# Fourth query group's transposes ahead of the keys' maximum, two edge sets moved from layer 2 to layer 1, and layer 0's softmax behind the second rows' norm

**Profile.** The page is one execution under the profiler, slowest core; times in us unless marked ns, Lnnn a source line. Parts: engine busy times, 40 slices in busy tenths (PEclk is TensorE's granted clock), DMA queues, the critical chain, the costliest instruction groups (busy, mean ns, idle before and its releaser), DMA issues.

```text
span 1743.1 us, 21842 instructions
## 1 busy us (share of the span) xinstructions
PE 1567.7 (90%) x6849; PEld 1207.3 (69%) x6849; DVE 1036.8 (59%) x2974; ACT 608.2 (35%) x1523; POOL 863.1 (50%) x892
## 2 busy tenths in 40 slices
PE   2787899999989999988898989897989899999998
PEld 1565677777767777767686777766767777874457
DVE  4986535444454455655676677765556666677541
ACT  6662533344333343322322323221331121146830
POOL 4306777777777774170345455567025465502310
PEclk9899999999999999999999999999999999999999
DMA  5101000000210002041222222223122222400002
GB/s 184 35 27 38 14 3 2 2 2 3 59 24 2 2 2 72 16 128 37 63 62 77 61 85 70 76 82 127 37 68 75 72 77 81 84 14 1 1 1 74
DMA packets 50258, 84.50 MB, mean 48 GB/s; under 512 B 21068, under 2 KB 34527, under 8 KB 49120
## 3 DMA queue, kind: packets, MB, share of 16 engines
q0 software_dynamic: 32656, 56.25, 11.7%
q1 hardware_dynamic: 17488, 26.86, 4.8%
HBM read 74.99 MB, written 8.07 MB: 48 GB/s over the span
## 4 chain that ended last, share of the span: by engine, by line
PE 77%; DVE 10%; ACT 4%; issue 4%; POOL 2%; DMA 1%; DVEq 1%; SPq 0%; ACTq 0%
PE P L1066 20%; PE P L1056 16%; PE P L1093 9%; PE P L936 8%; PE P L992 6%; PE P L962 4%; PE P L909 3%; PE P L1233 2%; PE P L1155 2%; PE P L1145 2%; DVE AGG L1625 2%; POOL MSG L866 2%; PE P L947 1%; PE P L987 1%; DVE ST L1422 1%
## 5 line engine op out<-in xcount | busy, mean ns | idle before, releaser
L866 POOL DMA_INDIRECT MSG<-support_rows,REC x416 | 402.2, 967 | 462.2 <-PE P L1093 339.0
L849 POOL DMA_INDIRECT edge_records<-REC x392 | 387.7, 989 | 123.3 <-issue 123.0
L1056 PE MATMUL P<-big,W 128*128 128x250 f32 (+1 forms) x1280 | 367.8, 436 | 13.5 <-ACT UT L1358 7.0
L1066 PE MATMUL P<-W,UT 128*125 128x256 f32 x1600 | 356.9, 380 | 0.4
L1066 PEld LDWEIGHTS P<-W,UT 128*125 128x125 f32 x1600 | 296.3, 188 | 48.3 <-issue 5.7
L1056 PEld LDWEIGHTS P<-big,W 128*128 128x128 f32 x1280 | 239.6, 193 | 107.5 <-issue 18.1
L1625 DVE TENSOR_TENSOR AGG<-P,AGG 125x256 f32 x416 | 176.3, 424 | 176.4 <-PE P L1093 159.6
L1358 ACT ACTIVATE UT<-P,COLS 128x375 f32<-128x375 f32 (+1 forms) x320 | 166.1, 522 | 278.2 <-PE P L1056 277.8
L1093 PE MATMUL P<-MSG,HOT 128*125 128x256 f32 x832 | 204.3, 389 | 33.1 <-DVE HOT L1598 11.7
L1250 ACT ACTIVATE big<-P,COLS 128x250 f32<-128x250 f32 (+1 forms) x240 | 110.4, 524 | 289.2 <-PE P L909 289.2
L1093 PEld LDWEIGHTS P<-MSG,HOT 128*125 128x125 f32 x832 | 154.9, 191 | 74.2 <-DVE HOT L1598 39.4
(11 more groups left out here) (236 smaller groups left out, 1816.6 us busy)
## 6 DMA issues: line engine op xcount, KB each, us to landing
W<-in_w SPq DMA_DIRECT2D x8, 1024.0 KB, 5.2
MSG<-support_rows,REC POOLq DMA_INDIRECT x416
edge_records<-REC POOLq DMA_INDIRECT x392, 2.1
AGG<-in_x SPq DMA_DIRECT2D x5, 625.0 KB
support_rows<-MSG SPq DMA_DIRECT2D x5, 625.0 KB
out<-X SPq DMA_DIRECT2D x6, 500.0 KB
WQK<-in_w_qk SPq DMA_DIRECT2D x8, 256.0 KB, 4.4
WVO<-in_w_vo SPq DMA_DIRECT2D x4, 512.0 KB, 3.4
```

The costliest lines, as they stand in the source:

```text
L849: pool.indirect_dma_start(rec_d, bass.IndirectOffsetOnAxis(ap=REC0[:, e, 3:4].bitcast(I32), axis=0), REC0[:, e, :], None).then_inc(sent[i] ...
L866: pool.indirect_dma_start(MSG[:, n % UNIT, :], None, sup_d, bass.IndirectOffsetOnAxis(ap=REC3[:, n, 0:1].bitcast(I32), axis=0)).then_inc(s ...
L1056: mm = pe.matmul(WIDE[n % 2][:, 0:tiles * T], W1[:, k, j * 128:(j + 1) * 128], KX[g % 2][:, k, off * T:(off + tiles) * T], start=(k == 0), ...
L1066: mm = pe.matmul(bank[0:T, i * D:(i + 1) * D], UT[h][:, j, at], W2[:, j, :], start=(j == 0), stop=(j == FB - 1))
```

**Starting point.**

| what | value |
|---|---|
| time, median of 3 (lowest to highest) | 1741.93 us (1741.71 to 1747.82) |
| profiled execution, its span | 1745.19 us, 1743.1 us |
| TensorE busy | 1567.7 us (90%) |
| VectorE, GpSimd, ScalarE busy | 59%, 50%, 35% |
| chain that ended last | TensorE 77%, VectorE 10%, ScalarE 4% |
| 20 attend products of group 3 in layer 1 | 4.48 us |
| gathers of edge rows on GpSimd | 416, mean 967 ns |

**Task.**

```python
xn = layernorm(x)                                        # x: 3125 rows x 256
x = x + segment_sum((xn @ W)[src] * w, dst) + mix(xn)    # 50000 edges
x = x + ffn(layernorm(x))                                # slice attention
# mix: 4 layers, 8 heads of 32
for i in range(4):
    h = layernorm(x, g1, b1)
    q = softmax(heads(h @ Wq) * s, axis=-1)    # over the 32 columns of a head
    k = softmax(heads(h @ Wk) * s, axis=-2)    # over the 3125 rows
    x = x + (q @ (k.T @ heads(h @ Wv))) @ Wo + bo
    h = layernorm(x, g2, b2)
    x = x + gelu(h @ W1 + b1) @ W2 + b2
```

**Patch.** Three edits in the list of steps; no instruction is added or taken away. In the turns (1, 1) and (2, 1) `turned_q(l, 3)`, three steps of transposes, stands ahead of the last two up steps and of the keys' maximum and exponential, and no longer behind them. Of 104 edge sets, layer 1's group 3 has 4 and not 3, its group 4 10 and not 9, and layer 2's group 4 10 and not 12. In layer 0 `soften(0, 1)` comes after `calc_c(0, 1)`, the norm of the second batch of rows, and no longer before it.

```diff
 def head(l):
-    return attended(l, 0) + [("calc_c", l, 0)] + attends(l, 1) + [("EDGES",)] + joins(l, 1) + (
-        [("soften", 0, 1)] if l == 0 else []) + [("calc_c", l, 1)] + normed_c(l, 0) + [("bias", l, 0)]
+    return attended(l, 0) + [("calc_c", l, 0)] + attends(l, 1) + [("EDGES",)] + joins(l, 1) + [("calc_c", l, 1)] + (
+        [("soften", 0, 1)] if l == 0 else []) + normed_c(l, 0) + [("bias", l, 0)]
...
         if not last:
             s += queries(n, a) + [("slot", 2)]
+        s += turned_q(l, 3) if l and g == 1 else []
         s += slotted(ups(l, g, 1, 2), 10, 6) + [("kmax", n, a), ("kexp", n, a)]
-        s += turned_q(l, 3) if l and g == 1 else []
         if not last:
             s += [("qexp", n, a)]
...
-TURN_SETS = {(1, 3): 3, (1, 4): 9, (2, 0): 7, **{(2, g): 12 for g in range(1, NG)}, (3, 0): 7, **{(3, g): 10 for g in range(1, NG - 1)}}
+TURN_SETS = {(1, 3): 4, (1, 4): 10, (2, 0): 7, **{(2, g): 12 for g in range(1, NG - 1)}, (2, 4): 10, (3, 0): 7,
+             **{(3, g): 10 for g in range(1, NG - 1)}}
```

**After the run.** Change in run time: -0.35%.

| | before | changed |
|---|---|---|
| median (lowest to highest) | 1742.32 us (1738.2 to 1753.22) | 1740.78 us (1735.47 to 1742.46) |
| executions | 20 | 20 |
| profiled execution, its span | 1745.19 us, 1743.1 us | 1738.14 us, 1736.1 us |

The ratio is 0.9965, 95% interval 0.9951 to 0.9979; 0.35% of 1742 us is 6.1 us. The ratio is the better measure here. The times of each kernel fall into two clusters (before 11 from 1738.2 to 1742.4 us and 9 from 1747.5 to 1753.2 us, changed 7 from 1735.5 to 1738.1 us and 13 from 1740.7 to 1742.5 us), each median lies at the rim of a cluster, and so the medians are only 1.5 us apart where the means are 5.3 us apart. The forecast was 1728.3 us, 13.6 us less than before.

What follows compares the result with a forecast made beforehand. The prediction took TensorE, busy for 90% of the span, to bound the kernel. Gains of 9.5 us (transposes), 3.5 us (edge sets) and 0.6 us (layer 0's softmax) summed to 13.6 us, so 1728.3 us, between 1723.0 and 1735.0 us.

Steps and rivals of the forecast that it cites:

- the stalls looked at: TensorE's waits at the fourth query group's transposes, 3.29 us in layer 1 and 5.44 us in layer 2, and 0.79 us in layer 0.
- The fourth group's transposes ahead of the maximum: Layers 1 and 2: transposes put ahead of the last gelu products find ScalarE free; 3.2 and 6.4 us gained, about 9.5 us.
- The edge sets: Last groups: layer 2 loses two sets (-10.6 us), layer 1 gains one (+5.3), its fourth group one (+1.8); net about -3.5 us.
- Layer 0's softmax: Layer 0, softmax behind the second rows' norm: TensorE's 0.79 us wait goes, 0.2 us may come back; about -0.6 us.
- The counter-case: Layer 1's tenth set stalls on its gather, attend products meet VectorE's joins: about 1743 us; within 0.5% had chance 0.13.
- The sum: Whole kernel: 9.5 + 3.5 + 0.6 = 13.6 us gained, so 1728.3 us; faster by over 0.5% had chance 0.85.

Runs made afterwards that it cites:

- the repeat: The changed kernel as it is, executed again beside the one with the shorter scatter on the same chip: median 1737.19 us, ratio 0.9948 of before.

**Why the prediction was wrong.**

The forecast was 13.6 us of gain (1728.3 us, range 1723.0 to 1735.0); measured were 0.35%, 6.1 us, in one set of runs and 0.52%, 9.1 us, in another. The direction was right, the size was not.

**Main cause: a wait in turn (1, 3) that takes the earlier gain back.** Turn (l, g) is the work on group g of layer l, both counted from 0. The edge records that GpSimd scatters to DRAM and reads back land at their own time, and VectorE's first one-hot matrices wait for them in front of the norm that TensorE needs next. In both profiles of the changed kernel the records landed at about 673 us, VectorE waited 4.4 us, TensorE 4.9 us, and with the slow products after it the turn took 7.0 us more than before (70.70 for 63.72 us). Before, they landed at about 663 us, and neither engine waited. With 28 of the 392 scatters left out and all else as changed, the records landed some 37 us earlier, the turn took 63.67 us, and the kernel took 1729.8 us against 1737.2 us for the changed kernel on the same chip. With the waiting step moved behind the norm the changed kernel took 0.9914 of before's time and not 0.9965 or, in the repeat, 0.9948.

The wait is not all the change's doing. That the records landed 10 us later belongs to the execution and not to the order of steps, as said under what stays open; such an execution would cost the kernel before some 2 us there too, by an estimate. By the same estimate some 5 of the 7.0 us are lost by the change.

Step by step:

- *TensorE bounds the kernel, so a change of order pays where it stands idle.* Right for the stalls looked at. What failed is the step from there to the end: the stretch behind the stalls was said to have slack and their terms were taken as gained in full, as if nothing later had a clock of its own. That stretch was looked at for 7 us only. The first meeting point with another engine came some 90 us later: before the change VectorE reached the records 3.0 us after their landing, so of any gain ahead of it only 3.0 us were free even with an early landing; with a late one not even layer 1's 2.9 us were.
- *The fourth group's transposes ahead of the maximum, 3.2 and 6.4 us (9.6, which the sum took as 9.5).* Right. Alone they gave 2.9 and 7.1 us, and the kernel with them alone took 0.992 of before. Of the 7.1 us, 5.0 are the stall itself (5.44 to 0.40 us), 1.8 a wait for an edge set in front of it, and 1.4 the 20 attend products, which had run slowly behind it (5.84 for 4.48 us); 1.1 go back to the new wait for a join. Together with the moved sets layer 2's part was 4.8 us.
- *The edge sets (each four chunks of gathered edges, dealt out to the turns), 3.5 us.* Mis-sized. Two sets fewer in layer 2's last group gave 9.4 to 11.1 us (10.6 forecast), the tenth set in layer 1 cost 5.7 to 6.4 us (5.3 forecast), the fourth one 1.7 us (1.8 forecast): net 2.0 us in the changed kernel. Overlooked was that every later set comes at another point of GpSimd's row of gathers. A pause of 2.23 us ahead of the 114th gather now falls in front of the last set ahead of turn (2, 1)'s attend products. With it go 2.3 us in that turn, and 4.6 us in the execution with the sets alone; this is read from the traces, no run moved the pause by itself. The sets alone gave a ratio of 0.9991 (0.9966 to 1.0016).
- *Layer 0's softmax, 0.6 us.* The wait of 0.79 us went. From layer 0's first attend products to the next the old order took 54.63 to 55.10 us in four profiles and the new one 54.42 to 54.79 us in four: some 0.3 us, too little to be seen in the times.
- *The counter-case* named joins behind the maximum and a stall of the tenth set. Both exist. The join costs 1.12 us. In the turn with the tenth set TensorE waits 3.65 and 3.03 us for gathered rows, where before it waited once, 2.85 us; but the set's price, 5.7 us, is near the forecast 5.3 us. Neither is what made the forecast miss.
- *The sum, 13.6 us.* The touched stages gave 9.7 us without the record wait and 2.7 us with it. That the measured gain is larger, and that the kernel with the shorter scatter came out near the forecast (15.0 us by the ratio), is in part luck: 4.6 us come from behind the last attend products, where TensorE ran slowly in the profile before and not in the changed kernel's, and no term of the forecast was for that.

By the page TensorE: Matmul & The Clock Gate of the Trainium skill, section "What's actually happening", the array's clock falls to 1.2 GHz when TensorE has been idle and returns to 2.4 GHz with work. The trace agrees. The changed kernel's stretches around the wait (us, TensorE busy, granted clock, DMA share, GB/s):

```profile
670.00:676.00 6.00, 5.51 (x17) 1.00 0.40 155
676.00:681.50 5.50, 0.86 (x4) 0.72 0.34 111
681.50:686.00 4.50, 4.50 (x11) 0.59 0.19 58
686.00:692.00 6.00, 6.00 (x33) 1.00 0.16 45
```

After 4.87 us of idling the granted clock is 0.59, near the lower level, which is 0.5, and 8 products take 4.53 us where 2.69 us is usual: a wait of 4.87 us cost 7.0 us.

By the page DMA: Bandwidth & Descriptors of the Trainium skill, section "SWDGE vs HWDGE vs iDMA", the descriptors of transfers issued from GpSimd are written by code that runs on GpSimd. The length of the scatter would then be GpSimd's own work and not depend on TensorE's order. The traces agree: 392 scatters of 0.96 us at the median with 0.30 us between them took 512 to 517 us from the first to the read back, with TensorE's order changed or not.

What stays open: the front of the kernel is early (layer 0's attend products at 160.8 to 161.3 us) or late (164.9 to 166.1 us), in profiles of either order of steps. With the late front the scatter starts 5 to 7 us later and takes 4 us longer (517 for 512 to 513 us), and the records land near 673 and not near 663 us. The granted clock of the first 200 us was 0.91 in the four late ones and 0.94 to 0.96 in the four early ones; what decides it was not tried, nor how often each comes in executions without a profile. All that moves the changed kernel's loss between 0.7 us (as with the transposes alone and an early landing; the changed kernel itself has no profile with one) and 7.0 us, and a late landing would cost the kernel before some 2 us as well, by an estimate: VectorE would come at 666.1 + 4.2 = 670.3 us, with the records at 672.3 us. Open as well is why the stretch from the last attend products to the end took 240.64 to 243.62 us in the three profiles with the old numbers of edge sets and 238.89 to 239.06 us in the five with the new ones; no run shows that the sets are the reason.

**What to carry to other kernels.**

A gain on the bounding engine reaches the end only if every later meeting point with a chain of its own length (here a scatter of 500 us on an engine that is busy half the time) has slack for it: look for the first step that waits for such a chain, and read its slack in the trace before the change. A wait for such a chain is best put behind the work of its engine that others need: moving one step behind the norm was worth 0.3 to 0.5% here. And a step in a row of transfers is not free to move: all later ones shift with it, and a pause may then fall where it hurts.

**What the runs showed of the hardware.**

- GpSimd's row of 416 indirect gathers has a pause of 2.23 to 2.40 us that nothing in the profile explains, against the usual 0.30 us. It stands ahead of the 114th gather in all eight profiles. With the old numbers of edge sets a second one (2.28 to 2.31 us) stands ahead of the 226th, 112 gathers on; with the new ones only 0.64 us are left there. Ten to twelve of the 392 scatters take 1.5 to 2.2 us and not 0.96 us.
- Executions differ by 4 to 5 us already at layer 0's first attend products, up to which all the kernels do the same steps, and by 4 us in a stretch of layer 3: the granted clock from 1375 to 1400 us was 0.80 in the profile before and 1.00 in the changed kernel's, and the changed kernel took 71.08 us there in one profile and 74.82 us in another. Single profiles must be compared stage by stage; their spans alone (1743.1, 1736.1 and 1740.1 us) would have misled.
